# A gated cross-attention block on one core: x handed in transposed as well, centred weights, a down projection split over x and the heads

### Which function is being tuned?

```python
def block(x, ctx, mask, g_xattn, g_ffn, rms_scale, q_w, kv_w, out_w, router_w, lora_down, lora_up):
    xn = rmsnorm(layernorm(x)) * (1 + rms_scale)          # (4, 1024, 512)
    mn = rmsnorm(ctx) * (1 + rms_scale)
    q = rope(einsum('BTD,NDH->BTNH', xn, q_w), pos=1024 + t) * 128 ** -0.5   # 4 heads of 128
    k, v = einsum('BSD,cKDH->cBSKH', mn, kv_w)            # one key/value head
    k = rope(k, pos=s)
    p = softmax(where(mask, q @ k, -2.38e38))
    x = x + tanh(g_xattn) * einsum('BTNH,NHD->BTD', p @ v, out_w)
    y = layernorm(x)
    gates = softmax(top2(y[:, 0] @ router_w.T))           # per batch, 8 experts
    down = einsum('blh,erh->bler', y, lora_down)          # 8 x 16 = 128 rows
    return x + tanh(g_ffn) * (y + einsum('bler,ehr,be->blh', down, lora_up, gates))
```

### What does the change do?

The host hands x and ctx in twice: tokens on the partitions, and dimensions on the partitions. The query projection reads the unnormalised x of the second form; the mean of x is taken out by centring the query weights once, and the inverse deviation of a token scales its logits in the operation that takes the minimum. The down projection reads the same unnormalised x, with centred down weights, and adds the product of the heads' output with the folded weights out_w x down, which TensorE computes once; the second norm's inverse deviation is applied in the last operation, to the up projection's result. The router reads one normalised row. Keys and values are projected in one product with tokens on the partitions, keys are rotated there and then turned. The sum of the rotated queries moves from VectorE to GpSimd, the low part of x to GpSimd as well, and the last affine step from GpSimd to ScalarE. The output keeps the token-major layout of its buffer. Four slots for each chunk, one for each head, hold the other work. The diff is cut to its core; lines that begin with # name the engine.

```diff
--- before.py
+++ after.py
...
-            def turn_norm(t, full):
-                for k in range(KC):
-                    last = turn(tbank[t % 2][:, k * P:(k + 1) * P], norm[:, t, k * P:(k + 1) * P])
-                last.then_inc(s[full], 1)
...
-                    pool.tensor_scalar(norm[:, t, :], xb[cc][:, t, :], nm1[:, t:t + 1], rs1[:, t:t + 1],
-                                       ALU.add, ALU.mult).then_inc(s["xn_ready"], 1)
...
-                    pool.tensor_scalar(ctx_raw[:, j, :], ctx_raw[:, j, :], smallc[:, t0 + j, 2:3], 1.0,
-                                       ALU.mult, ALU.mult).then_inc(s["ctx_normed"], path.unit)
...
-                act.activation(norm[:, t, :], x2[:, t, :], ACT.Identity, bias=small2[:, t, 2:3],
-                               scale=small2[:, t, 1:2]).then_inc(s["y_ready"], 1)
...
# GpSimd, new
+            def x_low(c, home, ks):
+                for k in ks:
+                    pool.wait_ge(s["x_hi"], 4 * c + k + 1)
+                    pool.tensor_tensor(xT[home][1][:, k, :], xraw[:, k, :], xT[home][0][:, k, :].bitcast(F32), ALU.subtract)\
+                        .then_inc(s["x_done"], 1)
...
+            def q_sum(n):
+                pool.wait_ge(s["q_sin_ok"], n + 1)
+                pool.wait_ge(s["q_cos_ok"], n + 1)
+                pool.tensor_tensor(q_rot[n % 2][:, :], q_rot[n % 2][:, :], q_swap[n % 2][:, :], ALU.add)\
+                    .then_inc(s["q_sum"], 1)
...
# ScalarE, new
+            def x_high(c, home, ks):
+                for k in ks:
+                    act.wait_ge(s["xd_in" + "ab"[k // 2]], 16 * (c + 1))
+                    if k == ks[0] and c >= 2:
+                        act.wait_ge(s["dx_full"], c - 1)
+                    copy(xT[home][0][:, k, :], xraw[:, k, :], "x_hi")
...
+            def affine(c, t):
+                act.wait_ge(s["ln2_step"], 5 * (2 * c + t // 2 + 1))
+                if t == 0 and c % 2 == 0:
+                    act.wait_ge(s["y_ready"], c // 2 + 1)
+                act.activation(xb[c % RING][:, t, :], xb[c % RING][:, t, :], ACT.Identity, bias=ln2s[:, c % 2, 4, t:t + 1],
+                               scale=ln2s[:, c % 2, 2, t:t + 1]).then_inc(s["aff_ready"], 1)
...
# VectorE, new
+            def centre_wq(f):
+                dve.wait_ge(s["mq_full"], f + 1)
+                for k in range(KC):
+                    dve.scalar_tensor_tensor(out=raw_q[:, f, k, :], in0=raw_q[:, f, k, :], scalar=rms1[:, k:k + 1],
+                                             in1=lg[:, f * 512:f * 512 + GK], op0=ALU.mult, op1=ALU.subtract)\
+                        .then_inc(s["wc_ok"], 1)
...
+            def keys_rope(u):
+                dve.wait_ge(s["ctx_step"], 4 * (u + 1))
+                dve.wait_ge(s["ktab_in"], 16 * (u + 1))
+                if u:
+                    dve.wait_ge(s["kt_full"], u)
+                dve.wait_ge(s["v_hi"], 2 * u + 2)
+                for kt in range(KT):
+                    o = kt * GK
+                    inv = smallc[:, 2, kt:kt + 1]
+                    for dst, src, turn in ((k_rot[:, kt, :], db[:, o:o + HD], ktab[:, kt, 0, :]),
+                                           (k_sin[:, kt, 0:64], db[:, o + 64:o + HD], ktab[:, kt, 1, 0:64]),
+                                           (k_sin[:, kt, 64:HD], db[:, o:o + 64], ktab[:, kt, 1, 64:HD])):
+                        dve.scalar_tensor_tensor(out=dst, in0=src, scalar=inv, in1=turn, op0=ALU.mult, op1=ALU.mult)\
+                            .then_inc(s["k_step"], 1)
+                dve.wait_ge(s["k_step"], 6 * (u + 1))
+                dve.tensor_tensor(k_rot[:, :, :], k_rot[:, :, :], k_sin[:, :, :], ALU.add).then_inc(s["k_sum"], 1)
...
+                        dve.tensor_tensor_reduce(probs[:, i % 2, qt, :], lg[:, qt * GK:(qt + 1) * GK], bias[:, c // 2 % 2, :],
+                                                 rs1[:, c % 2, qt:qt + 1], 3.4e38, ALU.add, ALU.min,
+                                                 lmin[:, i % 2, qt:qt + 1]).then_inc(s["lg_min"], 1)
...
+            def final(c, t):
+                x2 = xb[c % RING][:, t, :]
+                dve.wait_ge(s["up_full"], 4 * c + t + 1)
+                dve.wait_ge(s["aff_ready"], 4 * c + t + 1)
+                dve.scalar_tensor_tensor(out=x2, in0=up_bank(c, t)[:, :], scalar=ln2s[:, c % 2, 1, t:t + 1], in1=x2,
+                                         op0=ALU.mult, op1=ALU.add).then_inc(s["fin_done"], 1)
...
# TensorE, new
+            def wq_mean(f):
+                pe.wait_ge(s["q_in" + str(f)], 16)
+                sums(lg[:, f * 512:f * 512 + GK], lambda k: rms_mean[:, k:k + 1].to_broadcast([P, P]),
+                     lambda k: raw_q[:, f, k, :]).then_inc(s["mq_full"], 1)
...
+            def out_down():
+                pe.wait_ge(s["wot_in"], 16)
+                pe.wait_ge(s["wd_ok"], 1)
+                for h in range(NH):
+                    last = sums(ob[:, h * ER:(h + 1) * ER], lambda k: raw_o[:, k, h * HD:(h + 1) * HD], lambda k: wd32[:, k, :])
+                last.then_inc(s["wod_full"], 1)
...
+            def q_proj(c, h, home):
+                n = 4 * c + h
+                if h == 0:
+                    pe.wait_ge(s["wq_ok"], 4)
+                elif n == 2:
+                    pe.wait_ge(s["wq_ok"], 8)
+                for k in range(KC):
+                    if h == 0:
+                        pe.wait_ge(s["x_done"], 4 * c + k + 1)
+                    for j, (p, q) in enumerate(((0, 0), (0, 1), (1, 0))):
+                        last = pe.matmul(q_bank(n)[:, :], wq[p][:, k, h * HD:(h + 1) * HD], xT[home][q][:, k, :],
+                                         start=(k == 0 and j == 0), stop=(k == KC - 1 and j == 2), skip_group_check=True)
+                last.then_inc(s["q_full"], 1)
...
+            def keys_values(u):
+                pe.wait_ge(s["wkv_ok"], KC)
+                pe.wait_ge(s["c_done"], 2 * u + 2)
+                for kt in range(KT):
+                    product(db[:, kt * GK:(kt + 1) * GK], lambda p, k: cT[p][:, k, kt * P:(kt + 1) * P],
+                            lambda q, k: wkv[q][:, k, :], KC).then_inc(s["kv_full"], 1)
...
+            def turn_keys(u):
+                pe.wait_ge(s["k_sum"], u + 1)
+                for kt in range(KT):
+                    last = turn((enc if u == 0 else ob)[:, kt * P:(kt + 1) * P], k_rot[:, kt, :])
+                last.then_inc(s["kt_full"], 1)
...
+            def down_x(c, home):
+                product(db[:, :], lambda p, k: wdn[p][:, k, :], lambda q, k: xT[home][q][:, k, :], KC, stop=False)\
+                    .then_inc(s["dx_full"], 1)
+            def down_e(c):
+                product(db[:, :], lambda p, h: wod[p][:, h, :], lambda q, h: eT[q][:, (4 * c + h) % HEADS, :], NH, start=False)\
+                    .then_inc(s["dn_full"], 1)
...
+                for c in range(N):
+                    i, n, u = 4 * c, 4 * (c + 1), c // 2 + 1
+                    first, last, odd = c == 0, c == N - 1, c % 2 == 1
+                    turn_probs(i)
+                    if first:
+                        pe.wait_ge(s["wc_ok"], 8)
+                    logits(i + 1)
+                    if first:
+                        q_read(2)
+                        q_proj(0, 3, 0)
+                    else:
+                        pe.wait_ge(s["pv_done"], i)
+                        pe.wait_ge(s["wod_ok"], 1)
+                        down_e(c - 1)
+                    weigh(i)
+                    if first:
+                        pe.wait_ge(s["v_done"], 2)
+                        pe.wait_ge(s["k_sum"], 1)
+                        down_mean()
+                    else:
+                        pe.wait_ge(s["wo_ok"], NH)
+                        if c >= 2:
+                            pe.wait_ge(s["fin_done"], 4 * (c - 1))
+                        out_proj(c - 1, 0)
+                        q_read(n)
+                        out_proj(c - 1, 1)
+                    turn_probs(i + 1)
+                    logits(i + 2)
+                    if not last:
+                        if first:
+                            q_read(3)
+                        else:
+                            pe.wait_ge(s["res_done"], 4 * (c - 1) + 2)
+                        q_proj(c + 1, 0, (c + 1) % 2)
+                    if odd:
+                        turn_first(c // 2)
+                    weigh(i + 1)
+                    if odd:
+                        router(c // 2)
+                    elif not first:
+                        pe.wait_ge(s["res_done"], 4 * (c - 1) + 1)
+                        out_proj(c - 1, 2)
+                    turn_probs(i + 2)
+                    logits(i + 3)
+                    if odd:
+                        pe.wait_ge(s["rt_read"], c // 2 + 1)
+                        out_proj(c - 1, 2)
+                    if not first:
+                        if last:
+                            pe.wait_ge(s["res_done"], 4 * (c - 1) + 2)
+                        else:
```

(220 more changed lines are left out.)

2017 lines of the change are left out of this document (913 added, 1104 removed).

### What does the profiler show before the change?

How to read it: one execution, slowest core, us unless ns; L and a number is a source line. 1 busy time by engine, 2 the same in 40 slices (tenths; PEclk the granted TensorE clock), 3 DMA queues, 4 the chain that set the end, 5 groups by cost and what they waited for, 6 DMA issues and landing times.

```text
span 497.7 us, 7773 instructions
## 1 busy us (share of the span) xinstructions
PE 425.3 (85%) x2285; PEld 350.6 (70%) x2285; DVE 350.4 (70%) x859; ACT 255.2 (51%) x596; POOL 239.9 (48%) x494
## 2 busy tenths in 40 slices
PE   0167858998999989999999899989999999978863
PEld 0156746787788778877878778877878788866642
DVE  1645567678968788588877886679777976767332
ACT  1334546447654665556635765456544764474130
POOL 2430344347636474457544663377353762544240
PEclk9996959999999999999999999999999999999979
DMA  7470000011040201020041102020301002002002
GB/s 213 155 205 2 0 1 1 1 43 42 2 152 4 81 2 73 13 86 1 20 132 44 43 1 87 1 85 1 125 27 52 35 1 86 0 1 77 9 3 90
DMA packets 18033, 24.85 MB, mean 50 GB/s; under 512 B 5424, under 2 KB 7480, under 8 KB 17856
## 3 DMA queue, kind: packets, MB, share of 16 engines
q1 hardware_dynamic: 17920, 24.27, 15.0%
q0 software_dynamic: 64, 0.00, 0.0%
HBM read 15.88 MB, written 8.39 MB: 49 GB/s over the span
## 4 chain that ended last, share of the span: by engine, by line
PE 48%; DVE 12%; ACT 10%; issue 7%; POOL 6%; DMA 3%; SPq 0%; DVEq 0%; POOLq 0%; ACTq 0%
PE tp L1200 16%; PE bank L1200 13%; PE lg L1200 9%; ACT probs L579 4%; PE enc L1332 3%; PE bank L1205 3%; DMA probs<-in_ctx_dram 3%; DVE xT_l L778 2%; ACT pT_h L550 2%; PE tp L1205 2%; DVE probs L837 2%; ACT xT_h L550 2%; PE enc L1200 2%; DVE st L786 1%; ACT norm L591 1%
## 5 line engine op out<-in xcount | busy, mean ns | idle before, releaser
L386 POOL TENSOR_SCALAR probs<-probs,lrec 128x256 f32<-128x256 f32 x128 | 58.8, 477 | 77.2 <-DVE lrec L843 71.2
L579 ACT ACTIVATE probs<-probs,lmin 128x256 f32<-128x256 f32 x128 | 63.7, 500 | 47.8 <-DVE lmin L837 47.8
L1205 PE MATMUL bank<-ident,norm 128*128 128x128 f32 x256 | 39.1, 288 | 25.3 <-POOL norm L376 16.6
L778 DVE TENSOR_TENSOR xT_l<-bank,xT_h 128x512 fp32r<-128x512 f32 x64 | 42.4, 685 | 18.8 <-ACT xT_h L550 18.5
L1205 PEld LDWEIGHTS bank<-ident,norm 128*128 128x128 f32 x256 | 29.5, 146 | 34.6 <-issue 18.9
L837 DVE CUSTOM_DVE_ANT_0 probs<-lg,bias 128x256 f32<-128x256 f32 x128 | 47.0, 420 | 8.1 <-PE lg L1200 7.4
L1200 PE MATMUL tp<-wo_h,eT_h 128*128 128x512 f32 x128 | 51.1, 399 | 1.5 <-DVE eT_l L778 1.5
L550 ACT ACTIVATE xT_h<-bank 128x512 fp32r<-128x512 f32 x64 | 36.7, 594 | 29.5 <-PE bank L1205 29.5
L438 POOL TENSOR_TENSOR q_sin<-q_swap,qtab 128x512 f32<-128x512 f32 x25 | 32.3, 1292 | 39.2 <-ACT q_swap L566 39.2
L1200 PE MATMUL tp<-wo_l,eT_h 128*128 128x512 f32 x128 | 50.5, 395 | 0.0
L1200 PE MATMUL tp<-wo_h,eT_l 128*128 128x512 f32 x128 | 50.5, 394 | 0.0
(11 more groups left out here) (179 smaller groups left out, 1181.7 us busy)
## 6 DMA issues: line engine op xcount, KB each, us to landing
x<-in_x_dram SPq DMA_DIRECT2D x16, 512.0 KB, 3.7
out_dram<-x SPq DMA_DIRECT2D x8, 1024.0 KB, 4.6
probs<-in_ctx_dram SPq DMA_DIRECT2D x4, 512.0 KB
qtab<-in_q_table_dram SPq DMA_DIRECT2D x1, 1024.0 KB, 7.9
ktab<-in_k_table_dram SPq DMA_DIRECT2D x4, 256.0 KB
norm<-in_L_xattn_out_w_dram SPq DMA_DIRECT2D x1, 1024.0 KB, 5.9
x<-in_L_xattn_kv_w_dram SPq DMA_DIRECT2D x1, 512.0 KB, 9.8
x<-in_L_ffn_lora_down_dram SPq DMA_DIRECT2D x1, 256.0 KB, 6.8
```

The costliest lines, as they stand in the source:

```text
L386: pool.tensor_scalar(p, p, lrec[:, h * T + qt:h * T + qt + 1], 1.0, ALU.mult, ALU.mult)\
L579: act.activation(p, p, ACT.Exp, bias=lmin[:, i:i + 1], scale=-1.0, accum_out=lsum[:, i:i + 1]).then_inc(s["ex_done"], 1)
L778: dve.tensor_tensor(dst, src, high.bitcast(F32), ALU.subtract).then_inc(s[done], inc)
L1205: return pe.transpose(dst, src, ident[0:n, 0:n])
```

### What were the times without the change?

| what | us |
|---|---|
| median of three runs | 499.62 |
| time of the profiled execution | 499.47 |
| its span | 497.7 |
| PE busy (2285 matmuls and transposes) | 425.3 (85%) |
| DVE busy | 350.4 (70%) |
| ACT busy | 255.2 (51%) |
| POOL busy | 239.9 (48%) |
| moved by DMA, mean over the span | 24.85 MB, 50 GB/s |

### Did it help?

The edit cost 10.5% of the run time.

The changed kernel takes 552.68 us (median of four, 549.81 to 554.67) against 499.72 us: 1.105 times as long, interval 1.100 to 1.111. The forecast was 462 us and faster; it is 53 us slower.

What follows compares the result with a forecast made beforehand. The prediction took TensorE to bound the kernel, its work counting almost one to one, plus idle at start and end. 499.6 less 19 of work and 22 of idle gave 458.6, plus 3 for stalls: 462 us, range 446 to 482.

Steps and rivals of the forecast that it cites:

- TensorE's work: Whole kernel: transposes go, heads' matmuls (22 us) and 8 us of means, folded weights and turned keys come; net about 19 us less.
- The idle in between: Between first 60 and last 23 us: waits for normalised x and y go, GpSimd stays near half busy; idle 22, not 30 us.
- the way to the other side: Heads' chain: GpSimd's 1.29 us operations and the context load make each of 32 heads wait some 2 us; about 504 us; slower 0.06.
- GpSimd's two added 1.29 us operations: Per 512 columns, x's low part and the queries' sum: 83 us in all against about 50 leaving; GpSimd stays near half busy.
- The start: First 60 us: statistics, norm, transpose and split before the first query projection go; TensorE idles about 20 instead of 29 us.
- stalls in the first chunk: First chunk, where weights are still being prepared: 3 us added to the forecast time.
- The end: Last 23 us: the second norm and its transposes before the down projection go; TensorE idles 7 instead of 12.6 us.

### Why was the prediction wrong?

The main cause of the 53 us is the order of GpSimd's queue around the last head of each chunk. A 0.2 us operation for the next chunk's deviations, whose input came late, stood ahead of the last head's normalisation, and both of these and five small operations of the second norm stood ahead of the next chunk's second query. With only these places changed (called the changed order below) the kernel took 504.2 us instead of 552.7, against 499.7 for the kernel before. Moving the deviations alone gave 1.0 us and moving the query alone 6.1 us: with one late place left, TensorE still had a wait of about 5 us in each chunk. The second cause is the context load of the first chunk, queued behind a load that waits for the weights: moved ahead of it, it gave 8.5 us alone (in a single run) and 6.1 us with the changed order, to 498.1 us.

The forecast of 462 us was TensorE's work plus its idle. Its work was put at 406 us and came to 435.6; its idle was put at 20 us in the first 60 us, 22 in between and 7 in the last 23 us, with 3 us added for stalls, and came to 26.8, 75.3 and 10.4.

**The idle in between, forecast as 22 instead of 30 us: the step that failed.** It came to 75.3 us. The forecast subtracted the waits that go, and took it that at half-busy engines no new wait would come. It looked at how busy GpSimd would be, and not at where in its queue each operation stands and for whom it waits. There was also less to subtract: of the 16.6 us of waits for the normalised x in the kernel before, 14.3 lie in the first 60 us. In the steady part alone, from 120 us to the last 68 us, TensorE's idle went from 12.5 to 45.9 us. The forecast named waits of 2 us at each of 32 heads by way of slow GpSimd operations as the way to the other side, 504 us; the waits that came were one gap of 5 us a chunk, made by short operations in the wrong place, while GpSimd itself was idle, and the measured time lies 49 us above even that.

**No term for the clock: missing.** The 5 us gap drops TensorE to half clock for 4 us after it. The same instructions of four chunks kept it busy for 205.4 us with the gaps and 194.7 us without them, 2.7 us a chunk; the idle is 4.2 us a chunk. Together that is 6.8 us a chunk, and seven chunks make 48 us, what the run gave. The Trainium skill (TensorE: Matmul & The Clock Gate, HAM oscillation — how this bites in real kernels) describes a loop in which each round's wait lets the next round start at the lower clock. The trace agrees: in the kernel after, 1.00 in the 3 us before each of the seven gaps and 0.50 in the 4 us behind it (0.57 behind the first), and 1.00 throughout the four middle chunks with the gaps gone.

**TensorE's work, forecast as 19 us less: right in sign, and right in size by luck only in the steady chunks.** With the changed order, at full clock, four middle chunks have 194.7 us of TensorE work against 204.3 us before, 9.6 us less; eight chunks would be 19 us less. But the forecast's 19 was 27 us saved less 8 us for the means, the folded weights and the turned keys, and the means and folded weights are done once, in the first chunk, outside these windows. So the saving was put too high: a transpose was priced at 0.15 us, while in a full stretch of the kernel before eight of them take 0.79 us to the start of the next instruction, 0.10 us each. And the added work was put too low: the means and folded weights alone took 12.3 us with the changed order and the context load moved. There TensorE is busy for 418.0 us over the whole span against 425.3 before, only 7.3 us less.

**That GpSimd's two added 1.29 us operations would not bound the kernel: right.** They cost 1.29 and 1.38 us, 84.8 us in all where 83 were forecast, but some 76 us left GpSimd and not 50: it was busy for 249 us against 240 before. TensorE's idle fell by more than half in four chunks (31.2 to 14.5 us) with all of that work in place. The Trainium skill (Trainium Architecture — The Big Picture, The five engines, in one table) says that GpSimd is not for streaming elementwise work, at half VectorE's speed. The trace agrees on the speed, 1.29 us for 128x512 against 0.69 us on VectorE, but the speed was not what cost the time here.

**The start, forecast as 20 instead of 29 us of idle, and 3 us for stalls in the first chunk: too small.** The first 60 us idle 26.8 us. The next 60 us idle 24.3 us against 12.0 before, gaps of 12.0 and 5.9 us among them. The context load accounts for 5.7 us of it: with it ahead, TensorE is busy for 41.4 us there instead of 35.7. With the changed order and the context ahead, the first 60 us run at clock 0.77 (0.91 before) and the last 68 us at 0.90 (0.94 before). What part of the low clock each gap of the start owes was not tried.

**The end, forecast as 7 instead of 12.6 us of idle: right in sign, too small.** The last 23 us idle 10.4 us.

So the work that the change takes from TensorE is real, but worth 1.0 us a chunk of 53.3 with the changed order (52.3 against 53.3), since 2.4 us less work comes with 1.4 us more idle. Even the best kernel tried, 498.1 us, stays 36 us above the forecast: TensorE has 12 us more work than forecast and idles 78.3 us, where the kernel before idles 72.4 and the forecast has some 50. Of the 78.3 us, 40.3 lie between the first 60 and the last 23 us. No run tried to remove them.

### What carries over to other kernels?

When a change moves operations between engines whose queues run in a fixed order, write down for each wait of the busiest engine the whole loop of queues behind it, and ask of every operation ahead in those queues when its own inputs come; a half-busy engine can hold the kernel with an operation of 0.2 us. If a repaired wait leaves the time unchanged and another of the same size comes up, that is a sign of a loop with several late places, and only the chain read in order of time shows them all. Count a gap in each round of the loop twice, once as idle and once as the clock that it costs.

### What did the runs show of the hardware that had not been expected?

A gap of 5.06 us put the granted clock at 0.50 for the next 4.0 us, while waits of 1.0 to 1.6 us, two or three in each chunk with the query and the deviations in their new places, left it at 1.00 over four chunks (209 us). Short waits close together did lower it: at the end of the kernel before, waits of 2.3, 1.0 and 1.4 us between 475.3 and 481.7 us came with a clock of 0.50 from 480.3 to 485.7 us. The GpSimd operation that takes a power of 128x2 numbers takes 0.70 us, more than a third of the 1.84 us of normalising four 128x256 tiles, so a few tiny operations on it weigh as much as real work in a latency chain.
